# Gate and up of two experts interleaved in a mixture-of-experts kernel

## The diff under test

Expert 0 and expert 15 stay alone; the others form seven pairs (1,2) to (13,14). In a pair, the 64-row passes of both experts come first, then the 128-row passes of the first expert's blocks 0 to 4, then the sixth blocks of both, the next transpose and down of the expert before the pair; then blocks 0 to 4 of the second expert, a transpose, and down of the first. Blocks 0 to 4 of gate lie in bank 0 or 1 and those of up in bank 3 or 4; the sixth blocks of both experts share banks 2 and 5. Down has bank 6 alone (bank 7 for expert 15), the transposes bank 7 (bank 5 for experts 0 and 1). ScalarE and VectorE work on five blocks and one block in place of three and three, with a single buffer for silu and product, and a transpose runs one expert further ahead.

```diff
-Y_BANKS = (0, 1, 2, 5, 7, 3, 4)
+Y_BANKS = (0, 1, 2, 3, 4, 5, 6)
+BATCHES = [(0,)] + [(e, e + 1) for e in range(1, E - 1, 2)] + [(E - 1,)]
...
+        def group(e, h):
+
+            cut = 3 if e in BATCHES[0] + BATCHES[-1] else FK - 1
+            return (0, cut) if h == 0 else (cut, FK)
...
+        def gate_at(e, f, up=0, n=1):
+            if e in BATCHES[0] + BATCHES[-1]:
+                b, c = f // 3, f % 3
+            elif f < FK - 1:
+                b, c = (e + 1) % 2, f
+            else:
+                b, c = 2, (e + 1) % 2
+            return bank[b + 3 * up][:, c * CAP:(c + n) * CAP]
...
+        def x_bank(e):
+            return bank[5] if e < 2 else bank[7]
+
+        def down_bank(e):
+            return bank[6] if e < E - 1 else bank[7]
...
             def gate_up_low(e):
-
-                for h in range(2):
-                    if e >= 1:
-                        pe.wait_ge(h_ready, 2 * (e - 1) + h + 1)
-                    for i in range(FH):
-                        f0 = (h * FH + i) * 128
-                        for part, rows in ((0, slice(0, KB)), (1, slice(KB, 2 * KB))):
-                            pe.matmul(bank[2 * h + part][:, i * CAP:(i + 1) * CAP],
-                                      w_sb[rows, e % WRING, WB + f0:WB + f0 + 128], xT[rows, e % 2, CAP:2 * CAP],
-                                      start=(i == 0), stop=False)
...
+                pe.wait_ge(w_in[e % WRING], 16 * (e // WRING + 1))
+                pe.wait_ge(xT_ready, e + 1)
+                if e >= 1:
+                    pe.wait_ge(h_ready, max(2 * (e - 1), 1))
+                for f in range(FK):
+                    if e % 2 and f == group(e, 1)[0]:
+                        pe.wait_ge(h_ready, 2 * e)
+                    first = f == 0 or f == group(e, 1)[0] and (e % 2 == 1 or e == 0)
+                    for up, rows in ((0, slice(0, KB)), (1, slice(KB, 2 * KB))):
+                        pe.matmul(gate_at(e, f, up), w_sb[rows, e % WRING, WB + f * 128:WB + (f + 1) * 128],
+                                  xT[rows, e % 2, CAP:2 * CAP], start=first, stop=False)
...
             def down(e):
                 pe.wait_ge(wd_lo_ready, e + 1)
                 pe.wait_ge(hid_lo_ready, 2 * e + 2)
-                if e >= 2:
-                    pe.wait_ge(out_ready, e - 1)
+                if 1 <= e < E - 1:
+                    pe.wait_ge(out_ready, e)
...
-            for e in range(E):
-                pe.wait_ge(w_in[e % WRING], 16 * (e // WRING + 1))
-                pe.wait_ge(xT_ready, e + 1)
-                gate_up_low(e)
-                gate_up(e, 0)
-                gate_up(e, 1)
-                if e + 1 < E:
-                    turn_x(e + 1)
-                if e >= 1:
-                    down(e - 1)
+            for batch in BATCHES:
+                for e in batch:
+                    gate_up_low(e)
+                for e in batch:
+                    gate_up(e, 0)
+                    if e == 0:
+                        turn_x(1)
+                    if e == batch[0]:
+                        for other in batch:
+                            gate_up(other, 1, other == batch[-1])
+                    if e + 2 < E:
+                        turn_x(e + 2)
+                    if e >= 1:
+                        down(e - 1)
             down(E - 1)
...
             def silu_gate(e, h):
-                act.wait_ge(gu_done, 2 * e + h + 1)
+                if h == 0:
+                    act.wait_ge(gu_done, e + 1)
+                else:
+                    act.wait_ge(gu_rest, e + 2 if e % 2 and e < E - 1 else e + 1)
                 if e >= 1:
-                    act.wait_ge(h_ready, 2 * (e - 1) + h + 1)
-                act.activation(silu_g[:, h, :], bank[2 * h][:, 0:FH * CAP], ACT.Silu).then_inc(silu_ready, 1)
+                    act.wait_ge(h_ready, 2 * e)
+                act.activation(silu_g[:, hidden(e, h)], group_at(e, h, 0), ACT.Silu).then_inc(silu_ready, 1)
```

More of the change, by code:

```diff
@@ L38 @@
 NY_DVE = 4
-FH = FK // 2
 WG, WB, WD, WE = 0, 2 * F, 3 * F, 3 * F + FK * D
 EPS = 1e-5
-Y_BANKS = (0, 1, 2, 5, 7, 3, 4)
+Y_BANKS = (0, 1, 2, 3, 4, 5, 6)
+BATCHES = [(0,)] + [(e, e + 1) for e in range(1, E - 1, 2)] + [(E - 1,)]
 RING = 4
@@ L172, in build @@
         xT = sb("xT", [KA, 2, 2 * CAP])
[L173 to L176, removed]
+        silu_g = sb("silu_g", [128, FK * CAP])
+        hidT = sb("hidT", [128, FK * CAP])
+        hid_hi = sb("hid_hi", [128, 2, FK * CAP], F32R)
+        hid_lo = sb("hid_lo", [128, 2, FK * CAP], F32R)
         wd_hi = sb("wd_hi", [128, 2, FK * D], F32R)
@@ L219, in build @@
                              "base_out", "y_add", "y_in"))
-        x_psum, xT_ready, gu_done, silu_ready, h_ready, down_done, out_ready = (sem(n) for n in (
-            "x_psum", "xT_ready", "gu_done", "silu_ready", "h_ready", "down_done", "out_ready"))
+        x_psum, xT_ready, gu_done, gu_rest, silu_ready, h_ready, down_done, out_ready = (sem(n) for n in (
+            "x_psum", "xT_ready", "gu_done", "gu_rest", "silu_ready", "h_ready", "down_done", "out_ready"))
         o_hi_ready, o_lo_ready = sem("o_hi_ready"), sem("o_lo_ready")
@@ L257, in r_bank, with hidden, group_at @@
             return bank[6 + j % 2]
+        def group(e, h):
+            cut = 3 if e in BATCHES[0] + BATCHES[-1] else FK - 1
+            return (0, cut) if h == 0 else (cut, FK)
+        def hidden(e, h):
+            return slice(group(e, h)[0] * CAP, group(e, h)[1] * CAP)
+        def gate_at(e, f, up=0, n=1):
[6 more added lines that the diff above has]
+            return bank[b + 3 * up][:, c * CAP:(c + n) * CAP]
+        def group_at(e, h, up):
+            return gate_at(e, group(e, h)[0], up, group(e, h)[1] - group(e, h)[0])
+        def x_bank(e):
+            return bank[5] if e < 2 else bank[7]
+        def down_bank(e):
+            return bank[6] if e < E - 1 else bank[7]
         def m_bank(g):
@@ L636, in turn_x @@
                 for c in range(2):
-                    last = pe.transpose(bank[4][0:KA, c * CAP:(c + 1) * CAP], xg[:, e % RING, c * KA:(c + 1) * KA],
+                    last = pe.transpose(x_bank(e)[0:KA, c * CAP:(c + 1) * CAP], xg[:, e % RING, c * KA:(c + 1) * KA],
                                         ident[0:CAP, 0:CAP])
@@ L641, in gate_up_low, with gate_up @@
             def gate_up_low(e):
-                for h in range(2):
-                    if e >= 1:
-                        pe.wait_ge(h_ready, 2 * (e - 1) + h + 1)
-                    for i in range(FH):
-                        f0 = (h * FH + i) * 128
-                        for part, rows in ((0, slice(0, KB)), (1, slice(KB, 2 * KB))):
-                            pe.matmul(bank[2 * h + part][:, i * CAP:(i + 1) * CAP],
-                                      w_sb[rows, e % WRING, WB + f0:WB + f0 + 128], xT[rows, e % 2, CAP:2 * CAP],
-                                      start=(i == 0), stop=False)
[L653 to L660, removed]
+                pe.wait_ge(w_in[e % WRING], 16 * (e // WRING + 1))
[9 more added lines that the diff above has]
+                                  xT[rows, e % 2, CAP:2 * CAP], start=first, stop=False)
+            def gate_up(e, h, close=True):
+                f0, f1 = group(e, h)
+                for f in range(f0, f1):
+                    for up in range(2):
+                        w0 = WG + up * F + f * 128
+                        last = pe.matmul(gate_at(e, f, up), w_sb[:, e % WRING, w0:w0 + 128], xT[:, e % 2, 0:CAP],
+                                         start=False, stop=(close and f == f1 - 1))
+                last.then_inc((gu_done, gu_rest)[h], 1)
             def down(e):
@@ L669, in down @@
                     for f in range(FK):
-                        last = pe.matmul(bank[5 + k][0:CAP, 0:D], hid[:, k, f // FH, f % FH * CAP:(f % FH + 1) * CAP],
+                        last = pe.matmul(down_bank(e)[0:CAP, 0:D], hid[:, k, f * CAP:(f + 1) * CAP],
                                          w[:, k, f * D:(f + 1) * D], start=(m == 0 and f == 0),
@@ L862, in copy_xT @@
                 if e >= 2:
-                    act.wait_ge(gu_done, 2 * (e - 1))
-                act.copy(xT[:, e % 2, :], bank[4][0:KA, 0:2 * CAP]).then_inc(xT_ready, 1)
+                    act.wait_ge(gu_done, e - 1)
+                    act.wait_ge(gu_rest, e - 1)
+                act.copy(xT[:, e % 2, :], x_bank(e)[0:KA, 0:2 * CAP]).then_inc(xT_ready, 1)
             def silu_gate(e, h):
-                act.wait_ge(gu_done, 2 * e + h + 1)
+                if h == 0:
+                    act.wait_ge(gu_done, e + 1)
+                else:
+                    act.wait_ge(gu_rest, e + 2 if e % 2 and e < E - 1 else e + 1)
                 if e >= 1:
-                    act.wait_ge(h_ready, 2 * (e - 1) + h + 1)
-                act.activation(silu_g[:, h, :], bank[2 * h][:, 0:FH * CAP], ACT.Silu).then_inc(silu_ready, 1)
+                    act.wait_ge(h_ready, 2 * e)
```

(18 more changed lines are left out.)

## The computation

```python
topk_score, topk_ids = jax.lax.top_k(scores.T, capacity)      # 16 experts, 98 tokens each
xg = x[topk_ids]                                              # [16, 98, 192]
gate = jax.nn.silu(jnp.einsum('ecd,efd->ecf', xg, Wg))        # F = 768
up = jnp.einsum('ecd,efd->ecf', xg, Wu)
out = jnp.einsum('ecf,edf->ecd', gate * up, Wd)
out = out * topk_score[..., None]
y = jnp.zeros((n, d), x.dtype).at[topk_ids.reshape(-1)].add(out.reshape(-1, d))
```

## Baseline

| | us |
|---|---|
| median of 3 runs | 237.39 |
| time of the profiled execution | 237.56 |
| its span | 235.7 |
| PE busy | 216.8 (92%) |
| DVE busy | 148.1 (63%) |
| ACT busy | 100.1 (42%) |
| POOL busy | 87.8 (37%) |

### Its profile

One profiled execution on the slowest core, in us unless ns is written; L12 is line 12 of the kernel. 1 busy time (PEld: TensorE's weight loads), 2 busy tenths in 40 slices (PEclk: granted clock), 3 DMA queues, 4 the chain that ended last, 5 costly groups with the idle time before them and its releaser, 6 DMA issues.

```text
span 235.7 us, 5029 instructions
## 1 busy us (share of the span) xinstructions
PE 216.8 (92%) x1960; PEld 179.0 (76%) x1960; DVE 148.1 (63%) x351; ACT 100.1 (42%) x221; POOL 87.8 (37%) x110
## 2 busy tenths in 40 slices
PE   7999999888989999999986999999999999999950
PEld 3545555787878876576576999999999999999950
DVE  5353669989766651999829655555555555555472
ACT  2031573254444354633245554444445554445502
POOL 9020435786744210331066244342435434342000
PEclk9999999999999999999999999999999999999996
DMA  6999995000000011100012289999999999511403
GB/s 204 389 302 417 420 432 231 3 3 0 23 17 20 17 34 34 56 0 0 0 46 76 72 290 329 310 300 321 298 331 305 328 309 311 218 16 14 118 0 102
DMA packets 10343, 39.46 MB, mean 167 GB/s; under 512 B 2489, under 2 KB 6014, under 8 KB 8272
## 3 DMA queue, kind: packets, MB, share of 16 engines
q1 hardware_dynamic: 7614, 36.47, 42.7%
q0 software_dynamic: 2560, 2.66, 6.0%
q10 hardware_dynamic: 146, 0.01, 0.0%
HBM read 36.07 MB, written 3.06 MB: 166 GB/s over the span
## 4 chain that ended last, share of the span: by engine, by line
PE 68%; DVE 21%; ACT 4%; DMA 3%; issue 2%; ACTq 0%; SPq 0%; DVEq 0%; POOLq 0%
PE banks L657 18%; PE banks L670 11%; PE banks L649 10%; PE banks L365 5%; PE banks L322 4%; DVE top_val L1245 3%; DVE pT L1132 3%; DVE top_idx L1240 3%; PE banks L445 3%; DVE rank_in L1250 3%; PE banks L353 3%; PE banks L474 2%; DVE wd_lo L1286 2%; PE banks L333 2%; PE banks L494 2%
## 5 line engine op out<-in xcount | busy, mean ns | idle before, releaser
L657 PE MATMUL banks<-xT,w_sb 128*128 128x98 f32 x384 | 46.7, 278 | 0.0
L657 PEld LDWEIGHTS banks<-xT,w_sb 128*128 128x128 f32 x384 | 44.1, 192 | 1.5
L1021 POOL DMA_INDIRECT y_rows<-o_exp,row_i x14 | 22.3, 1596 | 47.8 <-DMA y_rows<-o_exp,row_i 37.7
L1286 DVE TENSOR_TENSOR wd_lo<-w_sb,wd_hi 128x1152 fp32r<-128x1152 f32 x16 | 25.0, 1565 | 16.9 <-ACT wd_hi L876 16.9
L870 ACT ACTIVATE silu_g<-banks 128x294 f32<-128x294 f32 x32 | 13.3, 417 | 42.3 <-PE banks L657 42.3
L1281 DVE TENSOR_TENSOR hidT<-silu_g,banks 128x294 f32<-128x294 f32 x32 | 14.6, 460 | 25.9 <-ACT silu_g L870 25.9
L649 PE MATMUL banks<-xT,w_sb 64*128 64x98 f32 x384 | 25.3, 278 | 2.3 <-DVE hidT L1281 1.8
L649 PEld LDWEIGHTS banks<-xT,w_sb 64*128 64x128 f32 x384 | 22.7, 187 | 4.1 <-issue 2.6
L1005 POOL DMA_INDIRECT xg<-h_rows,row_i x16 | 16.8, 1051 | 18.4 <-DVE row_i L1270 10.1
L876 ACT CAST wd_hi<-w_sb 128x1152 fp32r<-128x1152 f32 x16 | 18.4, 1153 | 6.5 <-PE banks L670 6.5
L445 PE MATMUL banks<-v,pT 98*98 98x96 f32 x192 | 18.4, 252 | 0.7 <-DVE mix L1144 0.7
(11 more groups left out here) (168 smaller groups left out, 383.2 us busy)
## 6 DMA issues: line engine op xcount, KB each, us to landing
w_sb<-w_exp SPq DMA_DIRECT2D x16, 1728.0 KB, 7.8
x_sb<-x SPq DMA_DIRECT2D x6, 392.0 KB, 6.6
wproj_sb<-w_proj SPq DMA_DIRECT2D x2, 396.0 KB, 6.8
h_rows<-h SPq DMA_DIRECT2D x8, 73.5 KB
y_rows<-y_base SPq DMA_DIRECT2D x1, 588.0 KB
y<-y_rows SPq DMA_DIRECT2D x1, 588.0 KB, 4.1
wp_sb<-w_patch SPq DMA_DIRECT2D x3, 192.0 KB, 5.0
wsgu_sb<-ws_gu SPq DMA_DIRECT2D x1, 576.0 KB, 9.0
```

The costliest lines, as they stand in the source:

```text
L657: last = pe.matmul(bank[2 * h + part][:, i * CAP:(i + 1) * CAP], w_sb[:, e % WRING, WG + part * F + f0:WG + part * F + f0 + 128], xT[:, e ...
L1021: pool.indirect_dma_start(y_dram, bass.IndirectOffsetOnAxis(ap=row_i[:, e:e + 1], axis=0), o_exp[:, e % 2, :], None, compute_op=ALU.add).t ...
L1286: dve.tensor_tensor(wd_lo[:, e % 2, :], w_sb[:, e % WRING, WD:WE], wd_hi[:, e % 2, :].bitcast(F32), ALU.subtract).then_inc(wd_lo_ready, 1)
```

## Timing with the edit

Change in run time: +4.9%.

The kernel takes 250.12 us (median of 4 runs, 248.17 to 251.39) against 237.40 before: 1.049 times as long, 95% interval 1.043 to 1.056. Executions of one kernel differ in speed (in the later comparisons the kernel before took about 237 us at a mean granted clock of 0.99 in some, 240 to 246 us at 0.96 to 0.985 in others), so a median covers all executions, while every ratio with an interval compares the faster ones of both kernels.

What follows compares the result with a forecast made beforehand. The prediction took TensorE to bound the expert loop, about 6.15 us per expert. Seven pairs saving 0.19 us each, 1.3 us in all, with no new waits, took 237.39 to 236.0 us, range 234.8 to 238.4.

Steps and rivals of the forecast that it cites:

- TensorE bounds the loop: Expert loop: TensorE busy for all 30.00 us from 190 to 220 us, about 6.15 us per expert.
- What is saved is the change between 64-row and 128-row tiles, 0.19 us per pair, 1.3 us in all: Weight loads in the expert loop: gaps of 0.10 + 0.09 us at tile changes, one round dropped by each of seven pairs.
- The scatters go on at about 6.2 us, so the risk lies in the shorter lead of the gathers: GpSimd's scatter chain: about 6.2 us between starts; even experts' gathers issued only 3 to 4 us ahead, 12 before.
- VectorE, the single down bank and the shared product banks have room: New waits in the loop: some 3 us of five-block work against 4.7; scaling over 4 us spare, banks about 1; none open.
- The strongest way to a slower kernel is a late gather, about 240 us: Loop gathers 1 us late for six experts: 1.3 us lost, some 3 added; slower by over 2% given 0.07.
- Nothing is won at the head: Head: expert 1 still starts near 129.3 us, when VectorE's 4.67 us subtraction lets the first product through; no gain.

## Review

### Why the prediction was wrong

236.0 us was predicted, within 234.8 to 238.4, and 250.12 measured. The main cause, shown: the load of an expert's weights waits for down of an earlier expert, and pairing moves the ends of down to 4 and 8 us apart in place of 6.15. The loads (1.77 MB each) leave in bunches, and some scatters of the outputs and gathers of tokens, which share the DMA engines with them, land late (up to 9.3 and 9.8 us), and TensorE waits. In the kernel with pairs it waited 4.06 and 2.89 us for gathers, then lost some 4.5 us more at half clock. When only the loads were bunched in the old kernel (those of the even experts wait for one more down, so that loads leave in twos), it took 254.4 us, 1.057 times the kernel before. With the loads of the loop left out, the pairs took 237.3 us and the old kernel 240.9, and no scatter was waited for in the pairs.

- **TensorE bounds the loop.** Right before the change, and too coarse. The scatters came every 6.17 us, each issued only when the previous one had landed, against 6.15 us of TensorE work per expert: a second chain with next to no room. The prediction had this number, as about 6.2 us, and used it only to place the gathers.
- **What is saved is the change between 64-row and 128-row tiles, 0.19 us per pair, 1.3 us in all.** The mechanism is consistent with the rows, the size too small. A pair takes 11.92 us against 12.30, and without loads the loop is 2.5 us shorter over 12 experts, 0.42 per pair, twice the estimate. The gap between two weight loads is only half of what goes: by their starts, a pair's 64-row passes take 2.85 us in place of 3.02, its 128-row passes 5.42 in place of 5.52, and the down that 128-row passes now follow 1.65 in place of 1.76. The Trainium skill (TensorEngine Tiling (Array Packing), Key Properties) says that a change of tiling mode drains TensorE; the trace agrees, with gaps of 0.10 and 0.09 us in the loads at each change. That the whole 0.42 us is drain is not shown: the blocks were regrouped too.
- **The scatters go on at about 6.2 us, so the risk lies in the shorter lead of the gathers.** This step failed. The rate of the scatters was taken as a constant of the kernel, though it depends on when the loads leave. After the change they came every 7.1 us (in part because TensorE itself then ran late), and single ones landed after 9.3 us where 7.2 was the most before. The cue was there in the profile before: the DMA engines 92 to 97% busy in the loop, and the loads tied to the end of down.

```profile
core 0: us, PE busy (x) PEld busy (x) DVE busy (x) ACT busy (x) POOL busy (x), PEclk, DMA share, GB/s
148.00:154.00 6.00, 6.00 (x70) 5.80 (x68) 3.34 (x6) 2.88 (x6) 2.53 (x2) 1.00 0.92 321
154.00:160.00 6.00, 6.00 (x68) 5.87 (x68) 3.35 (x7) 2.95 (x6) 2.56 (x2) 1.00 0.97 315
```

- **VectorE, the single down bank and the shared product banks have room.** Right. None of the loop's TensorE waits in the kernel with pairs is for them, and the five-block operations took 0.58 to 0.67 us, less than the 0.70 to 0.77 that 5/3 of the old ones gives.
- **The strongest way to a slower kernel is a late gather, about 240 us.** The right place, but for another reason, mis-sized and given too little weight (0.07 for slower by over 2%). Its own premise, 1 us for each of six experts, comes to 237.39 - 1.3 + 6 = 242.1 us and not 240. It feared for even experts, whose gathers are begun 3 to 4 us ahead; what came was two waits of 4.06 and 2.89 us for the odd experts 7 and 11, whose gathers were begun 5.6 us ahead and landed after 9.8 and 8.7 us, and the half clock behind them, which the sum left out. A gather begun 3.2 us ahead was in time. Nor was lead the cure: with six token buffers in place of four no gather was late, and the kernel took 252.0 us, as VectorE waited 25.8 us for output buffers that the scatters held.
- **Nothing is won at the head.** Right. The first product still sets the start of expert 1, after 1.56 us of wait.

The Trainium skill (DMA: Bandwidth & Descriptors, Queues, rings and completion order) says that each DMA engine takes turns between its queues by packets. By that rule a scatter would still get its turn beside two loads; here the longest landed after 9.3 us with pairs and after 11.3 us with loads in twos, and none after more than 4.4 us without loads. In this kernel, turns do not keep a small transfer short.

What stays open: whether the scatters lose time in the engines' queues or in DRAM; and whether evenly spaced loads would let the pairs keep what they save. With the load of every second expert held back, so that loads left 7 and 5 us apart, two executions took 241.1 and 242.8 us and two 249.0 and 256.3; with a longer lead besides, the median was 249.3. Two estimates say that part of the loss may remain at any spacing. At 5.96 us per expert the loads alone ask for 1.77 MB / 5.96 us = 297 GB/s, 3% more than before. And scatters at the old 6.17 us would fall behind TensorE by 0.21 us per expert, 2.3 us over 11 of them. It was not tried. Nor is it known how much of the 250.12 us is the slow head of its executions, 1.63 us in the one profiled.

### What to carry to other kernels

Before reordering work on the busiest engine, list what its semaphores release: a freed buffer that starts a large transfer turns a new order on the engine into a new rhythm on the DMA engines. Compare the period of every chain that waits for its own DMA with the loop's period; where they match, as 6.17 and 6.15 us did here, the chain is a second bottleneck whose length is not a constant. And price a long wait of TensorE with the half-clock work behind it: it added some 4.5 us to 7 us of waiting here, while five shorter waits, 5.5 us together, added none in the pairs whose loads left 7 and 5 us apart.

### What the runs showed of the hardware

- A 98-row scatter lands in 3.3 to 4.4 us with the DMA engines otherwise nearly idle, in 3.3 to 7.2 us beside loads 6.15 us apart, in up to 9.3 us with two loads 4 us apart (10.9 with the longer lead besides), and in up to 11.3 us beside loads in twos. The share of the DMA engines does not tell these apart: it was 0.92 to 0.97 in the kernel before and 0.91 from 152 to 164 us in the kernel with pairs, where the longest landed.
- After a wait of 4.06 us the granted clock stood at 0.50 (1.2 of 2.4 GHz), with TensorE busy throughout from 166.27 us on, and was up only after about 172 us (0.50 from 171 to 172 us, 0.84 from 172 to 173).
- After shorter waits it fell in some executions and not in others. At the head, the 64-row passes of the first pair took 4.55 us in one kernel and 2.92 in another, behind 1.56 and 1.62 us of waiting. In the loop it stayed at 1.00 behind a wait of 2.01 us in the pairs whose loads left 7 and 5 us apart, and fell to 0.50 behind waits of 1.93 and 2.33 us in the old kernel with loads in twos.
